# The 64-token layer-1 matmuls are given a full-width stationary operand, padded with zeros

## The chip, the cores and the metric

The kernel runs on one core of a Trainium2 chip, as one program on one core. The metric is the device time of one execution in microseconds; lower is better. Below, PE is the matrix engine TensorE (PEld its weight loads), DVE is VectorE, ACT is ScalarE, POOL is GpSimd and SP is SyncE, whose queue issues most of the DMAs.

## The reference

There are 64 batches of 64 tokens, 256 features each, and a condition vector of 8 numbers per batch. Four layers follow one another, each with a residual. Layer 0 is a mixture of experts with a shared expert, layer 2 a linear layer with low-rank terms, layer 3 a one-of-eight expert. The change sits in layer 1, in which every batch has a weight matrix of its own, mixed from eight:

```python
def _L1_cond_ref(x, y, weight, mask, bias):
    masked_w = weight * mask[None, :, :]
    w_bot = jnp.einsum('bg,got->bot', y, masked_w)
    return jnp.einsum('bnt,bot->bno', x, w_bot) + bias
...
x = x + _L0_cond_ref(x, cond_8, ...)
x = x + _L1_cond_ref(x, cond_8, ...)
x = x + _L2_cond_ref(x, cond_8, ...)
x = x + _L3_cond_ref(x, cond_8, ...)
```

So a product of layer 1 is 64 tokens x 256 features with a 256 x 256 matrix that no other batch shares.

## The kernel before

Four batches form a unit `n` of the middle part (16 units, `NU`). Two batches share the 128 partitions: batch `j` of a pair has partitions 64j to 64j+63. A tile of 128 x 512 therefore holds four batches, as 2 pairs x 256 features.

The core's time has three parts. First the shared and the routed experts of layer 0 on the early half of the batches, and the mixing of the layer-1 matrices, which go to DRAM (`mixes`). Then, from about 822 us on, a long pipeline that works off the shared expert of the late half (`up_gate_late`, `down_late`) and, woven between its matmuls, layers 1 and 2 of all 16 units. Last, layer 3.

In the pipeline each engine has its order written out by hand, in `unit(k, xset)`; the engines meet only at semaphores. For one unit `n`, PE runs: `turn_x1(n)` (four transposes of the tile `x1` into `side_ps`, line 778), 24 matmuls of `up_gate_late`, `lora(n - 1)` (line 828), `layer1(n)` (line 789), 12 matmuls of `down_late` (lines 668 to 670), `turn_x2(n)` (line 802), 24 matmuls of `up_gate_late`, `base(n)`. Between them ACT copies the transposed tile out of `side_ps` to `X1` (`x1_out`, line 1133); DVE adds the result of layer 1 to `x1` (`mixed_x`, line 1606) and frees `x1`; POOL loads the mixed matrices of a later unit when both halves of `layer1` are done (`load_mix`, line 498).

`layer1(n)` has eight matmuls: 2 pairs x 2 chunks `c` of 128 input features x 2 batches `j`. The stationary operand is one batch's transposed tokens, 128 partitions x 64 columns; the moving operand is that batch's matrix, 128 x 256. The result is 64 partitions x 256, at partitions 64j. Two matmuls that stand next to each other (`j` = 0 and 1) thus write different halves of the partitions. Both operands are plain fp32. Nearly all other matmuls of the kernel are fp32r: their operands were split beforehand into a high and a low part, and one product is written as three matmuls.

PE waits before `layer1` for `x1t_done` (ACT's copy) and for `mix_in` (the matrices' load). The last unit, `n` = 15, stands outside the pipeline: nothing is left to put between its steps.

Of the kernel before, what the change touches and what calls it, by code (L numbers as in the profile page):

```python
# [34 lines left out]
ACT = mybir.ActivationFunctionType  # L35
AX = mybir.AxisListType

P = 128
NB, S, D = 64, 64, 256
E = 8  # L40
DC = D // P
# [17 lines left out]
PIECE = 1024  # L59
# [16 lines left out]
def build(nc, x, xT, cond, condT, w0, w1, mask, b1, w2, b2, w3, b3, out):  # L76
# [3 lines left out]
    with ExitStack() as ctx:  # L80
        def sb(name, shape, dt=F32):
            return ctx.enter_context(nc.sbuf_tensor(name, shape, dt))

        def sem(name):
            return ctx.enter_context(nc.semaphore(name))
# [6 lines left out]
        RS = sb("RS", [P, 4096], F32R)  # L92
        FS = sb("FS", [P, 2560])
        routing = sb("routing", [P, 1720])
        X1 = sb("X1", [P, 2 * D])
        yB = sb("yB", [P, 4 * NB], F32R)[:, :]
        ident = sb("ident", [P, P])
        one = sb("one", [P, 1])
# [28 lines left out]
        diag = acc[:, NB - 1, NB:NB + 4]  # L127
        diag_int = acc[:, NB - 1, NB + 4:NB + 8].bitcast(I32)

        x1t = X1[:, :].rearrange("p (k n) -> p k n", n=P)  # L130
        mats = [Wh[:, MAT + 2 * PIECE * k:MAT + 2 * PIECE * (k + 1)].bitcast(F32) for k in range(2)]
        rsplit = [t[:, SPARE + 768:SPARE + 1024] for t in (Wh, Wl)]
        x2h, x2l = (Wl[:, MAT + 2 * D * k:MAT + 2 * D * (k + 1)] for k in range(2))
# [37 lines left out]
        side_ps = bank[4]  # L171
# [22 lines left out]
        tables_ready = sem("tables_ready")  # L194
        raw_in = [sem(f"raw_in{k}") for k in range(NRAW)]
        split_step = sem("split_step")
        l2_split, split3 = sem("l2_split"), sem("split3")
        primed, up_pre, gate_pre, out_pre = sem("primed"), sem("up_pre"), sem("gate_pre"), sem("out_pre")
        biases_in, biases_added = sem("biases_in"), sem("biases_added")
        diag_step, diag_ready = sem("diag_step"), sem("diag_ready")  # L200
# [7 lines left out]
        x1t_done, l1_done = sem("x1t_done"), sem("l1_done")  # L208
# [166 lines left out]
        def _(pool):  # L375
# [25 lines left out]
            def split(k, at, done, first):  # L401

                hi, lo = Wh[:, at:at + PIECE], Wl[:, at:at + PIECE]
                pool.tensor_tensor(hi, raw[:, k, :], ones_like(PIECE), ALU.mult).then_inc(done, 1)  # L404
                pool.wait_ge(done, first + 1)
                pool.tensor_tensor(lo, raw[:, k, :], hi.bitcast(F32), ALU.subtract).then_inc(done, 1)  # L406
                pool.wait_ge(done, first + 2)
# [22 lines left out]
            for n in range(WPIECES):  # L430
                m, k = n // 2, n // 2 % 2
# [65 lines left out]
            def load_mix(u, buffer):  # L497
                pool.dma_start(mats[buffer], mixes[bass.ds(u, 1)].rearrange("a p n -> p (a n)"))\  # L498
                    .then_inc(mix_in[buffer], 16)
# [2 lines left out]
            pool.wait_ge(down_done, 2 * S1)  # L502
            load_mix(0, 0)
            load_mix(1, 1)
            pool.wait_ge(raw_in[2], at_raw[2] + 16)
            split(2, L2AT, l2_split, 0)
            with pool.Fori(1, UL - 1) as k:
# [42 lines left out]
        def _(pe):  # L550
# [35 lines left out]
            def load_expert(g):  # L586
                return pe.value_load(turn0[0:1, bass.ds(g - S0, 1)], min_val=0, max_val=E - 1)
# [54 lines left out]
            def up_gate_shared(g, xset, q, slot=0):  # L642
                n2 = 2 * g + q
                if q == 0:
                    pe.wait_ge(xl_done, g + 2)
                pe.wait_ge(hid_done, n2 - 1)
                for ps, part, done in ((gate_ps[q % 2], 0, gate_done), (up_ps[q % 2], 1, up_done)):
                    for j in range(2):
                        blocks = [quarter_at(q, part, slot) + c * 512 + j * P for c in range(DC)]
                        dst = ps[:, 2 * P * j:2 * P * (j + 1)].rearrange("p (g n) -> p g n", g=2)  # L650
                        mm = product(dst, [(Wh[:, at:at + P], Wl[:, at:at + P],
                                            two_groups(xset, 0, c), two_groups(xset, 1, c))
                                           for c, at in enumerate(blocks)])
                    mm.then_inc(done, 1)
# [104 lines left out]
            def token(k):  # L759
                return S1 + 2 * k  # L760

            def up_gate_late(k, xset, q):
                up_gate_shared(token(k), xset, q, slot=1)

            def down_late(k, q, first=False):
                if first:
                    down_shared(token(k), q, outs=pair_out_ps, slot=1, out_free=acc_done, freed=S1 - 1)
                else:
                    down_shared(token(k), q, outs=pair_out_ps, slot=1, out_free=x1_done, freed=2 * k + 1)

            def turn_x1(n, first=False):
                pe.wait_ge(x1_done, n + 1)
                if first:
                    pe.wait_ge(hl_done, 2 * S1 - 1)
                else:
                    pe.wait_ge(z_done, n)
                for c in range(4):
                    mm = pe.transpose(chunk(side_ps, c), chunk(x1, c), ident[:, :])
                mm.then_inc(t1_done, 1)

            def layer1(n, buffer):
                pe.wait_ge(x1t_done, n + 1)
                pe.wait_ge(mix_in[buffer], 8 * (n - buffer) + 16)
                for pair in range(2):
                    for c in range(DC):
                        m = mats[buffer][:, PIECE * c:PIECE * (c + 1)].rearrange("p (q b r) -> p b q r", q=8, b=4)
                        for j in range(2):
                            ps = side_ps[S * j:S * (j + 1), D * pair:D * (pair + 1)].rearrange("p (q r) -> p q r", q=8)
                            mm = pe.matmul(ps, x1t[:, 2 * pair + c, S * j:S * (j + 1)], m[:, 2 * pair + j],  # L789
                                           start=(pair == 0 and c == 0), stop=(c == DC - 1), skip_group_check=True)  # L790
                    mm.then_inc(l1_done, 1)

            def turn_x2(n, first=False):
# [44 lines left out]
            last = load_expert(S1 - 1)  # L838
# [7 lines left out]
            down_late(0, 0, first=True)  # L846
            turn_x1(0, first=True)
            up_gate_late(0, 0, 3)
            layer1(0, 0)
            down_late(0, 1)  # L850
            turn_x2(0, first=True)
# [3 lines left out]
            def unit(k, xset, last=False):  # L855

                n = 2 * k - 1
                down_late(k - 1, 2)
                turn_ranks(n - 1)
                turn_x1(n)  # L860
                up_gate_late(k, xset, 1)
                lora(n - 1)
                layer1(n, 1)
                down_late(k - 1, 3)
                turn_x2(n)
                up_gate_late(k, xset, 2)
                base(n)

                down_late(k, 0)
                turn_ranks(n)  # L870
                turn_x1(n + 1)
                up_gate_late(k, xset, 3)
                lora(n)
                layer1(n + 1, 0)
                down_late(k, 1)
                turn_x2(n + 1)
                if not last:
                    up_gate_late(k + 1, 1 - xset, 0)
                base(n + 1)
# [93 lines left out]
            with pe.Fori(0, G3 // NGATHER - 1) as ring:  # L973
                for k in range(NGATHER):
                    i, q = NGATHER * ring + 4 + k, (4 + k) % NGATHER
# [7 lines left out]
        def _(act):  # L983
# [27 lines left out]
            def hidden_hi_shared(h, n2):  # L1011
                act.wait_ge(hid_done, n2 + 1)
                act.wait_ge(down_done, n2 - 1)
                act.activation(hh[h], hid[h], ACT.Copy).then_inc(hh_done, 1)
# [93 lines left out]
            def gelu_late(k, q):  # L1108
                gelu(q % 2, 2 * (S1 + 2 * k) + q)

            def hidden_hi_late(k, q):
                hidden_hi_shared(q % 2, 2 * (S1 + 2 * k) + q)

            def split_unit(k, xset):
                for p in range(2):
                    split_x(S1 + 2 * k + p, p, free=2 * (S1 + 2 * k - 2), xset=xset)
# [13 lines left out]

            def x1_out(n):
                act.wait_ge(t1_done, n + 1)
                act.activation(X1[:, :], side_ps[:, :], ACT.Copy).then_inc(x1t_done, 1)

            def x2_hi(n):
                act.wait_ge(t2_done, n + 1)
# [15 lines left out]
            cross_over(0, 0, first=True)  # L1152
            gelu_late(0, 2)
            hidden_hi_late(0, 1)
            x1_out(0)
            split_unit(1, 1)
            gelu_late(0, 3)
# [7 lines left out]
            def unit(k, xset, last=False):  # L1165

                n = 2 * k - 1
                ranks_hi(n - 1)
                x1_out(n)
                hidden_hi_late(k, 0)  # L1170
                gelu_late(k, 1)
                hidden_hi_late(k, 1)
                x2_hi(n)
                cross_over(n + 1, UE - 1 + k)
                if not last:
                    split_unit(k + 1, 1 - xset)
                gelu_late(k, 2)

                ranks_hi(n)
                x1_out(n + 1)  # L1180
                hidden_hi_late(k, 2)
                gelu_late(k, 3)
                hidden_hi_late(k, 3)
                x2_hi(n + 1)
                cross_over(n + 2, NU - 1 if last else k + 1)
                if not last:
                    gelu_late(k + 1, 0)
# [622 lines left out]
```

## Time and profile before

| | us |
|---|---|
| median of 3 runs | 1273.12 |
| lowest and highest | 1268.97, 1274.07 |
| the profiled execution's own time | 1274.07 |
| its span in the trace | 1272.4 |
| PE busy in the span | 1224.9 (96%) |
| DVE, ACT, POOL busy | 643.9 (51%), 476.4 (37%), 476.5 (37%) |

The profile is of one execution, and that one has the highest of the three times. A matmul's record goes on until its result is written, so records of successive matmuls overlap, and the distance between their starts is what one costs. A plain fp32 matmul that is no transpose leaves two records. Granted clock is the share of TensorE's full speed that the chip allowed.

### The profile page before, as it was taken

The numbers are of one execution on the slowest core, as the hardware profiler recorded it, in microseconds if no ns is written. First come the engines' busy times: TensorE is split into PE (matmuls) and PEld (weight loads), VectorE is DVE, ScalarE is ACT, GpSimd is POOL, SyncE is SP. The second block draws the span as 40 slices with busy tenths as digits, with TensorE's granted clock in tenths as the row PEclk, the third lists the DMA queues.
The fourth block names the chain that finished last, engine by engine and source line by source line (L and its number), as shares of the span: only waits on it lengthen the run. The fifth ranks groups of instructions, "written<-read, shape, count | busy, mean of one in ns | idle before, by whom it ended". The sixth has DMA issues, their size and how long they took to land.

```text
span 1272.4 us, 29091 instructions
## 1 busy us (share of the span) xinstructions
PE 1224.9 (96%) x8000; PEld 1096.2 (86%) x8001; DVE 643.9 (51%) x1126; ACT 476.4 (37%) x889; POOL 476.5 (37%) x313
## 2 busy tenths in 40 slices
PE   7987999999999999999999999999999995999998
PEld 6987998888888888888888888999999984887787
DVE  6777575445445455454545454465555542433333
ACT  4354532232322223222322223343344332655554
POOL 2265589307144053260808260010000007888200
PEclk9998999999999999999999999999999997999999
DMA  7258993202112022130313120032233246444211
GB/s 216 61 171 246 278 266 92 67 12 81 47 46 82 14 64 62 33 95 16 95 33 95 44 68 15 19 146 92 99 105 118 85 146 209 148 131 142 64 49 41
DMA packets 130996, 123.82 MB, mean 97 GB/s; under 512 B 64512, under 2 KB 114944, under 8 KB 128896
## 3 DMA queue, kind: packets, MB, share of 16 engines
q1 hardware_dynamic: 114960, 56.56, 16.5%
q0 software_dynamic: 15984, 66.59, 16.1%
q8 instruction: 30, 0.49, 0.2%
q14 instruction: 22, 0.18, 0.0%
HBM read 97.42 MB, written 25.69 MB: 97 GB/s over the span
## 4 chain that ended last, share of the span: by engine, by line
PE 84%; POOL 4%; SPq 4%; DVE 3%; issue 3%; DMA 2%; ACT 1%; POOLq 0%; ACTq 0%; DVEq 0%
PE bank L572 14%; PE bank L573 14%; PE bank L574 14%; PE bank L925 6%; PE bank L624 5%; PE bank L626 5%; PE bank L625 5%; PE bank L609 5%; PE bank L946 3%; PE bank L789 2%; PE bank L668 2%; PE bank L670 1%; PE bank L669 1%; SPq L350 1%; POOL Wl L406 1%
## 5 line engine op out<-in xcount | busy, mean ns | idle before, releaser
L1443 DVE TENSOR_TENSOR FS<-bank,FS 128x512 f32<-128x512 f32 x200 | 138.1, 690 | 273.8 <-PE bank L574 237.5
L404 POOL TENSOR_TENSOR Wh<-raw,one 128x1024 fp32r<-128x1024 f32 x79 | 150.3, 1902 | 316.6 <-PE bank L626 283.4
L1002 ACT ACTIVATE FS<-bank 128x512 f32<-128x512 f32 x200 | 119.5, 597 | 328.7 <-PE bank L574 328.4
L572 PE MATMUL bank<-Wh,RS 128*128 (+1 forms) x576 | 227.0, 394 | 4.7 <-DVE Wl L1533 2.6
L573 PE MATMUL bank<-Wl,RS 128*128 (+1 forms) x576 | 226.5, 393 | 0.0
L574 PE MATMUL bank<-Wh,RS 128*128 (+1 forms) x576 | 225.0, 391 | 0.0
L406 POOL TENSOR_TENSOR Wl<-raw,Wh 128x1024 fp32r<-128x1024 f32 x79 | 191.1, 2419 | 6.2
L624 PE MATMUL bank<-Wh,RS 128*128 (+1 forms) x576 | 174.1, 302 | 0.1
L626 PE MATMUL bank<-Wh,RS 128*128 (+1 forms) x576 | 162.2, 282 | 0.0
L625 PE MATMUL bank<-Wl,RS 128*128 (+1 forms) x576 | 162.0, 281 | 0.0
L1009 ACT ACTIVATE RS<-bank 128x512 fp32r<-128x512 f32 x144 | 86.2, 599 | 172.8 <-PE bank L609 172.8
L572 PE MATMUL bank<-RS,Wh 128*128 128x256 f32 x448 | 130.9, 292 | 0.0
L572 PEld LDWEIGHTS bank<-Wh,RS 128*128 128x128 f32 x576 | 109.1, 189 | 24.5 <-DVE Wl L1533 3.0
L574 PEld LDWEIGHTS bank<-Wh,RS 128*128 128x128 f32 x576 | 108.6, 189 | 23.8
L573 PE MATMUL bank<-RS,Wh 128*128 128x256 f32 x448 | 128.3, 286 | 0.0
L574 PE MATMUL bank<-RS,Wl 128*128 128x256 f32 x448 | 128.2, 286 | 0.0
L573 PEld LDWEIGHTS bank<-Wl,RS 128*128 128x128 f32 x576 | 109.1, 189 | 17.2
L1447 DVE TENSOR_TENSOR RS<-bank,RS 128x512 fp32r<-128x512 f32 x144 | 99.5, 691 | 36.1 <-ACT RS L1009 36.0
L624 PEld LDWEIGHTS bank<-Wh,RS 128*128 128x128 f32 x576 | 109.2, 190 | 0.4 <-issue 0.4
L625 PEld LDWEIGHTS bank<-Wl,RS 128*128 128x128 f32 x576 | 109.4, 190 | 0.0
L626 PEld LDWEIGHTS bank<-Wh,RS 128*128 128x128 f32 x576 | 109.0, 189 | 0.0
L498 POOL DMA_DIRECT2D Wh<-mixes x16 | 8.5, 533 | 257.8 <-PE bank L789 171.6
(193 smaller groups left out, 2360.5 us busy)
## 6 DMA issues: line engine op xcount, KB each, us to landing
raw<-in_w POOLq DMA_DIRECT2D x87, 512.0 KB, 4.2
mixes<-acc SPq DMA_DIRECT2D x16, 1024.0 KB, 10.8
Wh<-mixes POOLq DMA_DIRECT2D x16, 1024.0 KB, 5.1
FS<-in_xT SPq DMA_DIRECT2D x200, 64.0 KB, 2.3
acc<-in_b SPq DMA_DIRECT2D x8, 640.0 KB, 6.2
acc<-x SPq DMA_DIRECT2D x72, 64.0 KB, 2.2
out_rows<-FS SPq DMA_DIRECT2D x72, 64.0 KB, 2.0
acc<-in_x SPq DMA_DIRECT2D x32, 128.0 KB, 2.9
```

Of the source, the lines that this page charges most:

```text
L404: pool.tensor_tensor(hi, raw[:, k, :], ones_like(PIECE), ALU.mult).then_inc(done, 1)
L406: pool.tensor_tensor(lo, raw[:, k, :], hi.bitcast(F32), ALU.subtract).then_inc(done, 1)
L572: pe.matmul(ps, ah, bh, start=(i == 0), stop=False)
L573: pe.matmul(ps, ah, bl, start=False, stop=False)
L574: mm = pe.matmul(ps, al, bh, start=False, stop=(i == n - 1))
L624: pe.matmul(ps, chunk(hh[h], c), wh, start=(h == 0 and c == 0), stop=False)
L625: pe.matmul(ps, chunk(hh[h], c), wl, start=False, stop=False)
L626: mm = pe.matmul(ps, chunk(hl[h], c), wh, start=False, stop=(h == 1 and c == 3))
L1002: act.activation(gl[h], gate_ps[h][:, :], ACT.Gelu_apprx_tanh).then_inc(gelu_done, 1)
L1009: act.activation(hh[h], turn_ps[h][:, :], ACT.Copy).then_inc(hh_done, 1)
L1443: TT(hid[h], up_ps[h][:, :], gl[h], ALU.mult).then_inc(hid_done, 1)
L1447: TT(hl[h], turn_ps[h][:, :], hh[h].bitcast(F32), ALU.subtract).then_inc(hl_done, 1)
```

## The change

The tile `X1` grows from 512 to 768 columns, four blocks of 192: 64 columns of batch 0, 64 columns of zeros, 64 columns of batch 1. POOL writes the zeros once, after it has issued the first two loads of mixed matrices, and a new semaphore `pads_made` holds PE and ACT until that is done. ACT's copy now writes around the zeros, as two instructions of 128 x 4 x 64. A matmul of layer 1 takes 128 columns of the block as its stationary operand: columns 0 to 127 (batch 0, then zeros) or 64 to 191 (zeros, then batch 1). Its result is 128 partitions wide and the two batches are summed in PSUM; the zeros add nothing to the other batch's half. The loops over `c` and `j` change places. There are eight matmuls as before.

```diff
-        X1 = sb("X1", [P, 2 * D])
+        X1 = sb("X1", [P, 3 * D])
...
-        x1t = X1[:, :].rearrange("p (k n) -> p k n", n=P)
+        x1p = X1[:, :].rearrange("p (k n) -> p k n", n=192)
...
             load_mix(0, 0)
             load_mix(1, 1)
+            pool.memset(x1p[:, :, S:2 * S], 0.0).then_inc(pads_made, 1)
             pool.wait_ge(raw_in[2], at_raw[2] + 16)
             split(2, L2AT, l2_split, 0)
...
                 for pair in range(2):
-                    for c in range(DC):
-                        m = mats[buffer][:, PIECE * c:PIECE * (c + 1)].rearrange("p (q b r) -> p b q r", q=8, b=4)
-                        for j in range(2):
-                            ps = side_ps[S * j:S * (j + 1), D * pair:D * (pair + 1)].rearrange("p (q r) -> p q r", q=8)
-                            mm = pe.matmul(ps, x1t[:, 2 * pair + c, S * j:S * (j + 1)], m[:, 2 * pair + j],
-                                           start=(pair == 0 and c == 0), stop=(c == DC - 1), skip_group_check=True)
+                    for j in range(2):
+                        for c in range(DC):
+                            m = mats[buffer][:, PIECE * c:PIECE * (c + 1)]
+                            ps = side_ps[:, D * pair:D * (pair + 1)].rearrange("p (q r) -> p q r", q=8)
+                            first, last = j == 0 and c == 0, j == 1 and c == DC - 1
+                            mm = pe.matmul(ps, x1p[:, 2 * pair + c, S * j:S * j + P],
+                                           m.rearrange("p (q b r) -> p b q r", q=8, b=4)[:, 2 * pair + j],
+                                           start=first and pair == 0, stop=last, skip_group_check=True)
                     mm.then_inc(l1_done, 1)
...
             up_gate_late(0, 0, 3)
+            pe.wait_ge(pads_made, 1)
             layer1(0, 0)
...
             def x1_out(n):
                 act.wait_ge(t1_done, n + 1)
-                act.activation(X1[:, :], side_ps[:, :], ACT.Copy).then_inc(x1t_done, 1)
+                for j in range(2):
+                    src = side_ps.rearrange("p (k j s) -> p k j s", k=4, j=2)[:, :, j, :]
+                    op = act.activation(x1p[:, :, P * j:P * j + S], src, ACT.Copy)
+                op.then_inc(x1t_done, 1)
...
             hidden_hi_late(0, 1)
+            act.wait_ge(pads_made, 1)
             x1_out(0)
```

PE's instructions at unit 0, before: the last of `up_gate_late`, then `layer1`, then `down_late`. The shapes are those of the result.

```order
L574 MATMUL bank<-RS,Wl 128x256
L789 MATMUL bank<-Wh,X 64x256 [waits mix_in0,x1t_done]
L789 MATMUL bank<-Wh,X 64x256 x7
L668 MATMUL bank<-Wh,RS 128x256 [waits hl_done]
L669 MATMUL bank<-Wl,RS 128x256
L670 MATMUL bank<-Wh,RS 128x256
```

And in the changed kernel, at the same place (its line 791 is the old line 789, its lines 669 to 671 the old 668 to 670):

```order
L575 MATMUL bank<-RS,Wl 128x256
L791 MATMUL bank<-Wh,X 128x256 [waits mix_in0,x1t_done,pads_made]
L791 MATMUL bank<-Wh,X 128x256 x7
L669 MATMUL bank<-Wh,RS 128x256 [waits hl_done]
L670 MATMUL bank<-Wl,RS 128x256
L671 MATMUL bank<-Wh,RS 128x256
```

Nothing has moved on PE; the eight results are 128 partitions wide and not 64, and the first of unit 0 has one more semaphore. On ACT, the copy at the same unit before, with what stands around it (line 1002 is `gelu_late`, 1014 `hidden_hi_late`, 996 the split of the next tokens):

```order
L1002 ACTIVATE FS<-bank 128x512 [waits hid_done,gate_done]
L1014 ACTIVATE RS<-FS 128x512 [waits down_done,hid_done]
L1133 ACTIVATE X<-bank 128x512 [waits t1_done]
L996 ACTIVATE RS<-FS 128x256 [waits up_done,xraw_in0]
L996 ACTIVATE RS<-FS 128x256 [waits up_done,xraw_in1]
```

And in the changed kernel (line 1139 is the old 1133):

```order
L1006 ACTIVATE FS<-bank 128x512 [waits hid_done,gate_done]
L1018 ACTIVATE RS<-FS 128x512 [waits down_done,hid_done]
L1139 ACTIVATE X<-bank 128x4x64 [waits t1_done,pads_made]
L1139 ACTIVATE X<-bank 128x4x64
L1000 ACTIVATE RS<-FS 128x256 [waits up_done,xraw_in0]
```

ACT's order is that of before, with one copy of 128 x 512 turned into two of 128 x 4 x 64.

## Rows read from the trace of the kernel before

**Rows 1.** The page, busy time by engine: us, share of the span, instructions.

```profile
PE 1224.9 (96%) x8000; PEld 1096.2 (86%) x8001; DVE 643.9 (51%) x1126; ACT 476.4 (37%) x889; POOL 476.5 (37%) x313
```

**Rows 2.** Windows of PE: length, PE busy (records), granted clock, DMA share, GB/s.

```profile
847.00:1036.00 189.00, 189.00 (x1505) 1.00 0.30 103
1036.00:1057.00 21.00, 16.71 (x112) 0.92 0.53 160
```

**Rows 3.** Waits of PE, 832 to 1060: total us, times, longest.

```profile
PE bank L572 <- DVE Wl L1617: 2.8, 2, 2.0
PE bank L802 <- DVE routing L1606: 0.8, 1, 0.8
PE bank L789 <- ACT X L1133: 0.7, 1, 0.7
```

**Rows 4.** Chain of waits, 900 to 935: start, us on the chain, instruction.

```profile
904.83 0.72 PE bank L828 x6
905.54 1.88 PE bank L789 x16
907.42 0.32 PE bank L668
...
909.05 0.44 PE bank L802 x4
...
920.12 1.88 PE bank L789 x16
```

**Rows 5.** Groups of PE by shape: partitions*columns, moving operand, records | busy us, mean ns.

```profile
L573 PE MATMUL bank<-RS,Wh 128*128 128x256 f32 x448 | 128.3, 286 | 0.0
...
L789 PE MATMUL bank<-Wh,X 128*64 128x256 f32 x256 | 31.2, 385 | 0.7 <-ACT X L1133 0.7
...
L573 PE MATMUL bank<-Wl 128*128 128x384 f32 x64 | 21.6, 338 | 0.0
...
L564 PE MATMUL bank<-routing 64*1 64x136 f32 x2 | 0.4, 273 | 0.1
L565 PE MATMUL bank<-routing 64*1 64x72 f32 x2 | 0.3, 222 | 0.0
```

**Rows 6.** Windows of 0.02 us, line 789 alone: records then in flight (x), clock.

```profile
905.47:905.49 0.02, 0.02 (x2) 0.02 (x2) 1.00 0.00 0
...
906.42:906.44 0.02, 0.02 (x4) 0.02 (x2) 1.00 0.00 0
```

**Rows 7.** Timeline of PE, 600 to 604 (512 moving columns, fp32r): start, us.

```profile
600.52 0.39 PE L573 MATMUL bank<-Wl,RS 128*128 x1
600.75 0.39 PE L574 MATMUL bank<-Wh,RS 128*128 x1
```

**Rows 8.** Groups of ACT by shape.

```profile
L1106 ACT ACTIVATE RS<-bank 128x256 fp32r<-128x256 f32 x36 | 13.8, 385 | 12.3 <-PE bank L910 12.3
...
L1133 ACT ACTIVATE X<-bank 128x512 f32<-128x512 f32 x16 | 9.6, 599 | 5.3 <-PE bank L778 4.1
```

**Rows 9.** Timeline of ACT, 916 to 920.

```profile
916.57 0.60 ACT L1133 ACTIVATE X<-bank 128x512 f32<-128x512 f32 x1
```

**Rows 10.** Groups of POOL.

```profile
L388 POOL MEMSET ident<- 128x128 f32 x1 | 0.2, 194 | 0.0
```

**Rows 11.** Timelines of POOL and ACT, 815 to 850.

```profile
825.27 1.04 POOL L498 DMA_DIRECT2D Wh<-mixes  x2 [71.45 <-PE bank L626]
...
829.76 0.60 ACT L1133 ACTIVATE X<-bank 128x512 f32<-128x512 f32 x1 [1.21 <-PE bank L778]
```

**Rows 12.** Timeline, 1048 to 1058, the last unit.

```profile
1051.22 0.60 ACT L1133 ACTIVATE X<-bank 128x512 f32<-128x512 f32 x1 [2.61 <-PE bank L778]
...
1051.87 1.95 PE L789 MATMUL bank<-Wh,X 128*64 128x256 f32 x16 [0.69 <-ACT X L1133]
...
1053.87 0.69 DVE L1606 TENSOR_TENSOR routing<-bank,routing 128x512 f32<-128x512 f32 x1 [2.73 <-PE bank L789]
```

**Rows 13.** Windows: PE, PEld, DVE, ACT, POOL busy; then granted clock, DMA share, GB/s.

```profile
1044.20:1047.70 3.50, 3.50 (x16) 3.50 (x16) 0.44 (x2) 0.00 (x0) 0.00 (x0) 0.51 0.54 212
1064.70:1078.40 13.70, 6.66 (x17) 4.85 (x17) 0.60 (x2) 5.02 (x8) 12.14 (x8) 0.50 0.51 167
```

More of the change, by code:

```diff
@@ L196, in build @@
         split_step = sem("split_step")
-        l2_split, split3 = sem("l2_split"), sem("split3")
+        pads_made, l2_split, split3 = sem("pads_made"), sem("l2_split"), sem("split3")
         primed, up_pre, gate_pre, out_pre = sem("primed"), sem("up_pre"), sem("gate_pre"), sem("out_pre")
```

## The prediction, made before the changed kernel was run

> **What bounds the kernel now.** I read the busy times first, then the windows of the stretch that the change touches, then PE's waits, then the chain of waits through one unit. PE is busy for 96% of the span [rows 1]. Layer 1 runs 16 times between 832 and 1054 us. From 847 to 1036 us PE is busy for 189.00 of 189.00 us, at the full clock of 2.4 GHz [rows 2]. The reader is to see that no engine can help or hurt there except by what PE itself has to do. All that PE waits for others from 832 to 1060 us is a few microseconds, and each of these waits is at the end, in or next to the last unit [rows 3]. The chain runs through PE alone from one layer 1 (905.54) to the next (920.12): 14.58 us a unit [rows 4]. So what a layer 1 costs PE more or less is paid 15 times in full; the sixteenth is a chain of its own.
>
> **What a layer 1 costs before.** Its 16 records take 1.88 us of the chain. The matmul behind it takes 0.32, where the six of line 828 ahead of it take 0.72, that is 0.12 each; so 0.20 us is lost on going back to full-width matmuls [rows 4]. Together 2.08 us.
>
> **Why two of them run at once.** Eight matmuls, 16 records: two records a matmul (256 for the 128 of the kernel). How long does one record keep the array? Records of fp32r grow from 286 to 338 ns between 256 and 384 moving columns, 0.41 ns a column, one column per cycle at 2.4 GHz. The plain fp32 records of lines 564 and 565 grow from 222 to 273 ns between 72 and 136 columns, 0.80 ns a column: two cycles each. A record of line 789 (256 columns, plain fp32) lasts 385 ns, 99 more than an fp32r record of as many columns, so it too goes over its columns twice [rows 5]. That is 512 cycles, 0.213 us, and 16 of them one after the other would need 3.41 us. They take 1.88. So they overlap. Two are in flight in the first 0.02 us, when a sequence would have one; in the middle there are four, each 0.385 us long, so one starts every 0.10 us or so [rows 6], where a sequence would allow one in 0.213. I read the two as the two batches `j`: they use different columns of the array and write different partitions. This is the choice on which the forecast rests, since the trace doesn't say which of the matmuls a record belongs to.
>
> The Trainium skill says the same in "TensorE: Matmul & The Clock Gate", Part 3, packing small matmuls: matmuls that address different column groups of the array run concurrently. By that rule the padding, which makes each matmul address all columns, gives the concurrency up; rows 6 agree with it.
>
> **The change, part by part.**
>
> *Layer 1 in the pipeline.* There are still 16 records of 256 columns. Each now fills the array, so none can run beside another. I price a record from both sides. The low side is 512 cycles, 0.213 us. The high side is an fp32r matmul that streams 512 columns: 600.52 to 600.75, 0.23 us from start to start [rows 7]. I take 0.216, near the low side, as line 789 is itself plain fp32: its eight pairs in 1.88 us, with the start of the first and the end of the last in it, leave no more than 0.235 a pair, and some of that is the change of width. 16 x 0.216 = 3.46 us (3.41 to 3.68). The 0.20 us behind it goes, as there is no narrow matmul to come back from: the four full-width transposes of line 802 (0.44 us) are followed by no such stretch. If it stays, add 0.20. So +3.46 - 2.08 = +1.38 a unit, with ends 3.41 - 2.08 = +1.33 and 3.68 + 0.20 - 2.08 = +1.80. Fifteen units: **+20.7 us** (+20.0 to +27.0).
>
> A page speaks for the change here: "TensorEngine Tiling (Array Packing)", Tiling Modes, in the Trainium skill, says that changing the tiling mode drains the engine. Row 4's 0.32 beside 0.12 agrees that something like this is paid. By that rule alone, with width costing nothing, the change would gain; that is the first rival below.
>
> *The weight loads.* They are of 128 columns instead of 64. PE's fp32r matmuls load 128 columns each and start every 0.12 us [rows 4]; a record of 0.216 us hides that. I take nothing; if it isn't hidden, the 3.68 of above covers it.
>
> *ACT's copy.* One instruction of 599 ns becomes two of 128 x 256; the nearest row, from a PSUM bank, has 385 ns [rows 8]. Two are 0.77, so +0.17 us, between 0 (they overlap) and +0.3 (the strided form is slower). In the pipeline it is hidden: the copy ends at 917.17 and its layer 1 starts at 920.12 [rows 9, 4], 2.9 us later. ACT stands at 37% [rows 1]; what is queued behind the copy is `hidden_hi_late`, for a `down_late` that stands behind the now longer layer 1. Only in the last unit, where PE waits for the copy [rows 3], does it count.
>
> *DVE and POOL behind layer 1.* `mixed_x` takes 0.69 us [rows 12] and is needed by `turn_x2` after 12 matmuls of `down_late`, 1.44 us at 0.12. That cover doesn't change, only both shift. `load_mix` is issued later by the same shift, two units ahead of its use.
>
> *The zeros.* A memset of 128 x 128 takes 0.194 us [rows 10]; this one has twice the columns, at most 0.39. POOL comes to it at 826.31, after two loads issued from 825.27 on, and ACT needs it at 829.76 [rows 11]. 3 us are to spare, so neither new wait holds. Behind it in POOL's queue the split of layer 2's weights moves by 0.4; it is first needed by DVE behind the first `mixed_x`, which waits for the longer layer 1. Nothing; without that cover 0.4 us, once.
>
> *The last unit.* It is serial: copy 1051.22, layer 1 from 1051.87, DVE at 1053.87 [rows 12]. Layer 1's 1.95 us from first start to last end becomes 15 x 0.216 + 0.385 = 3.63, +1.68. With ACT's +0.17: **+1.85 us** (+1.6 to +2.3).
>
> **Sum.** +20.7 + 1.85 = +22.5 us. The profiled execution took 1274.07 us: its span of 1272.4 and 1.7 around it. 1274.07 + 22.5 = 1296.6. That execution is the highest of three runs; from their median, 1273.12, the same sum is 1295.6. I take **1296 us**, +1.8%.
>
> **The clock.** PE runs at half clock (1.2 GHz) from 1044.2 to 1047.7, after its idle time in the last pipelined unit, and from 1064.7 to 1078.4, after it has idled for the last unit's chain [rows 13]. With everything 21 us later these may come out shorter or longer. The first costs about half of its 3.5 us, 1.7; the second holds 6.66 us of PE work, of which half, 3.3, is its price. So the clock can move the sum by some 3 us to either side. PE's idle time in this stretch grows by 1.8 us only.
>
> **Rivals.**
>
> *Width is free.* A record's pace could be set by something that doesn't depend on the columns of the stationary operand, and the two records in flight could be the two halves of one matmul, which would run together at full width too. For it: the trace doesn't name the matmul of a record. Against it: 512 cycles each and two at a time need either two sets of columns or twice the array. It would give 16 records in 1.88 us as now, or 16 x 0.108 = 1.73, and save the 0.20: -0.20 to -0.35 a unit, x 16 = -3 to -6 us, 1267 to 1270. Not slower. It decides if a layer 1 stays under 2.08 us on the chain.
>
> *The full price and more.* Records at the fp32r pace of 0.23 and the 0.20 kept: +1.80 x 15 + 2.3 = +29, 1302.
>
> *Some of it is absorbed.* If all of PE's idle time from 1036 to 1057 us, 21.00 - 16.71 = 4.3 us [rows 2], were taken up by what layer 1 grows: 1292. Against it: each of them is behind a layer 1 in the same chain, not beside it.
>
> *It doesn't do what it says.* Were full-width records still overlapped by half of their time, it would be 16 x 0.16 = 2.6 us a layer 1, +0.5 a unit, 1281. No row speaks for it.
>
> **How the numbers follow.** Forecast (pairs lost, 1291 to 1301): 0.82. Absorbed in part, 1292 or so, is within that range and I give it 0.03. Full price and more: 0.06. Width free: 0.06. Half overlapped: 0.03. A difference from no change can be told from about 0.5%, 6.4 us: 1266.8 to 1279.5. Slower: 0.82 + 0.03 + 0.06 + 0.03 = 0.94, less 0.02 for what I haven't seen, 0.92. Same: 0.06, of the width-free case, most of it. Faster: 0.02. The range of 1290 to 1301 holds the forecast with its bounds (+20.0 + 1.6 - 3 from the median, +27 at the top less the kept drain) and leaves out the other cases, less than 0.2.
>
> **What would show it.** Right: the line of layer 1 (791 after) has 256 records at 128*128, two and not four of them in flight in its middle, 3.4 to 3.5 us on the chain; the matmul behind it takes 0.12 again; the units are 15.9 to 16.0 us apart; the memset ends by 827; PE's waits stay as in rows 3. Wrong: records of layer 1 that still start two at a time, or units still 14.6 apart (width is free); a stretch of more than 0.12 behind layer 1, or more than 0.22 a record (the price is higher); new waits of PE on ACT's copy or on POOL.

## The result, and the profile after

The changed kernel takes 1292.49 us (median of 4 runs, 1291.98 to 1293.43), beside 1272.9 us (4 runs, 1268.97 to 1274.07) for the kernel before. The ratio is 1.0161, with a 95% interval of 1.0138 to 1.0183: slower, by 17.6 to 23.3 us of 1272.9. Forecast were 1296 us, 1290 to 1301, and slower.

First the busy times of the changed kernel, in the form of [rows 1]. PE has 21.4 us more, in as many records. ACT and POOL have less than a microsecond more. DVE's 7.4 us less isn't the change's: in e2 below, the same kernel but for the order of eight matmuls, DVE has 643.8.

```profile
span 1290.1 us, 29109 instructions
...
PE 1246.3 (97%) x8000; PEld 1125.5 (87%) x8001; DVE 636.5 (49%) x1126; ACT 477.2 (37%) x905; POOL 477.1 (37%) x314
```

Second, the group of layer 1 by shape (its line is now 791), which answers to the L789 row of [rows 5]: still 256 records with 256 moving columns, and one lasts as long as before. But the group's busy time is 57.9 us and not 31.2. That is the whole effect in one row: the same records, less on top of each other.

```profile
L791 PE MATMUL bank<-Wh,X 128*128 128x256 f32 x256 | 57.9, 379 | 0.7 <-ACT X L1139 0.7
```

Third, the chain of waits through one unit (start, us on the chain), as in [rows 4]. Layer 1 takes 3.45 us instead of 1.88, and the next layer 1 is 15.94 us later (909.13 to 925.07) instead of 14.58.

```profile
908.41 0.72 PE bank L831 x6
909.13 3.45 PE bank L791 x16
...
925.07 3.45 PE bank L791 x16
```

In a window of 0.02 us in the middle of that layer 1 (line 791 alone; records in flight in brackets) there are two records, where [rows 6] has four:

```profile
910.80:910.82 0.02, 0.02 (x2) 0.02 (x1) 1.00 0.00 0
```

The waits of PE between 830 and 1085 us are those of [rows 3], to the tenth of a microsecond and with nothing new from ACT or POOL:

```profile
PE bank L573 <- DVE Wl L1625: 2.8, 2, 2.0
PE bank L805 <- DVE routing L1614: 0.8, 1, 0.8
PE bank L791 <- ACT X L1139: 0.7, 1, 0.7
```

And the last unit, on the timeline of all engines, to be read against [rows 12]:

```profile
1066.96 0.66 ACT L1139 ACTIVATE X<-bank 128x256 f32<-128x256 f32 x2 [2.61 <-PE bank L779]
...
1067.68 3.72 PE L791 MATMUL bank<-Wh,X 128*128 128x256 f32 x16 [0.75 <-ACT X L1139]
1071.43 0.69 DVE L1614 TENSOR_TENSOR routing<-bank,routing 128x512 f32<-128x512 f32 x1 [4.56 <-PE bank L791]
```

ACT's two copies take 0.66 where one took 0.60; from ACT's start to DVE's start it is 4.47 us, before 2.65: +1.82.

### The profile page after: what moved, and what is told of

The parts are those of the page before. It is cut to its first block, busy times and chain, and to the rows that moved or that the text cites. A ratio compares the mean times of both kernels' runs of the same rounds, so it can differ in the third digit from the quotient of the medians.

```text
span 1290.1 us, 29109 instructions
## 1 busy us (share of the span) xinstructions
PE 1246.3 (97%) x8000; PEld 1125.5 (87%) x8001; DVE 636.5 (49%) x1126; ACT 477.2 (37%) x905; POOL 477.1 (37%) x314
## 4 chain that ended last, share of the span: by engine, by line
PE 83%; POOL 10%; DVE 2%; issue 2%; DMA 1%; ACT 1%; POOLq 0%; SPq 0%; ACTq 0%; DVEq 0%
PE bank L573 15%; PE bank L574 15%; PE bank L575 15%; PE bank L625 5%; PE bank L627 5%; PE bank L626 5%; PE bank L610 5%; POOL Wl L406 4%; PE bank L791 4%; POOL Wh L404 3%; PE bank L929 3%; PE bank L950 2%; PE bank L671 2%; PE bank L670 2%; PE bank L669 2%
```

## The experiments

The theory is that a narrow matmul (64 columns of the array) runs beside one in the other 64 columns, and that the padding gives this up. The main rivals: width alone sets the price; the new order of the loops does; the copy, the zeros and the waits do. Each edit below is against the kernel before or the changed one, as said. The kernel before ran again beside each group of experiments: 1272.4 us (19 runs) beside e1 to e4, 1270.84 (7 runs) beside e5 to e7. The ratios are to these.

### e1: narrow matmuls, the loops in the new order

Against the kernel before:

```diff
-                    for c in range(DC):
-                        m = mats[buffer][:, PIECE * c:PIECE * (c + 1)].rearrange("p (q b r) -> p b q r", q=8, b=4)
-                        for j in range(2):
+                    for j in range(2):
+                        for c in range(DC):
+                            m = mats[buffer][:, PIECE * c:PIECE * (c + 1)].rearrange("p (q b r) -> p b q r", q=8, b=4)
```

> The kernel before with one edit: the loops over c and j in layer 1 change places, stationary operands stay 64 columns wide, no padding. Theory (two matmuls run at once only if neighbours use different column groups): four records of one batch now stand in a row, so only the ones at a change of batch can overlap (3 of 16, and nothing overlaps within a batch): about 13 to 16 x 0.216 = 2.8 to 3.5 us a layer 1 plus the 0.2 us behind it, +0.9 to +1.6 a unit, 1287 to 1297 us. Rival (the two records in flight are the two halves of one matmul, or width alone sets the price): the order doesn't matter, 1.88 us as before, 1273 us.

Measured: 1272.82 us, ratio to before 1.0007 (0.9991 to 1.0022). No change; my expectation missed. On the chain, layer 1 takes 0.05 us more than before, and the 0.32 behind it is as it was:

```profile
905.15 1.93 PE bank L789 x16
907.07 0.32 PE bank L668
```

So the order of the loops costs next to nothing: 0.05 us a layer 1. It also didn't decide between the two readings of a pair of records: either the pair is the two halves of one matmul (the rival), or the array takes a matmul for its other columns although others stand ahead of it. That made e4 and e5 the ones to look at.

### e2: padded matmuls, the loops in the old order

Against the changed kernel, only the loops over `c` and `j` are changed back.

> The changed kernel with the loops over c and j back in the order of before; operands stay padded to 128 columns. Theory: full-width matmuls can't overlap in any order, 16 records at 0.216, 1292 us within 0.3%. Rival (the new order of the loops costs the time, not the padding): back to 1273 us.

Measured: 1292.55 us, ratio to before 1.0171 (1.015 to 1.0191), as the changed kernel; layer 1 again has 3.45 us of the chain. As expected: at full width the order doesn't matter either.

```profile
910.58 3.45 PE bank L791 x16
914.03 0.12 PE bank L669
```

### e3: the copy, the zeros and the waits, with the narrow matmuls

Against the changed kernel:

```diff
-                            mm = pe.matmul(ps, x1p[:, 2 * pair + c, S * j:S * j + P],
-                                           m.rearrange("p (q b r) -> p b q r", q=8, b=4)[:, 2 * pair + j],
-                                           start=first and pair == 0, stop=last, skip_group_check=True)
+                            mm = pe.matmul(ps, x1p[:, 2 * pair + c, P * j:P * j + S], m[:, 2 * pair + j],
+                                           start=(pair == 0 and c == 0), stop=(c == DC - 1), skip_group_check=True)
```

with `ps` and the loops of before.

> The changed kernel's tile of 768 columns, zeros, new waits and ACT's copy in two pieces, but the eight narrow matmuls of before in their order (64 columns, reading around the zeros). Theory: all of this is hidden save 0.15 us in the last unit, so 1273 us within 0.3%, layer 1 at 1.88 us. Rival (copy or waits carry part of the loss): 1275 to 1285 us, with PE waiting for ACT in line 1139 or POOL.

Measured: 1271.61 us, ratio 0.9995 (0.9983 to 1.0006). As expected: all that the change does outside PE is hidden, to within the interval (2.2 us less to 0.8 more). Layer 1 is at 1.88 us again, with the copy in two pieces:

```profile
904.10 1.88 PE bank L790 x16
905.98 0.32 PE bank L669
```

### e4: narrow matmuls, all in one half of the columns

Against the kernel before:

```diff
-                            ps = side_ps[S * j:S * (j + 1), D * pair:D * (pair + 1)].rearrange("p (q r) -> p q r", q=8)
+                            ps = side_ps[0:S, D * pair:D * (pair + 1)].rearrange("p (q r) -> p q r", q=8)
...
-                                           start=(pair == 0 and c == 0), stop=(c == DC - 1), skip_group_check=True)
+                                           start=(pair == 0 and c == 0 and j == 0), stop=(c == DC - 1), skip_group_check=True)
```

> The kernel before with all eight matmuls of layer 1 writing partitions 0 to 63, so both batches of a pair are summed there and the other half keeps what the transposes left (the output of layer 1 is not that of the reference). Order and 64-column width as before. Theory: neighbours share a column group, no overlap, 16 x 0.216 = 3.45 us and 0.2 to 0.3 us of change of width: 3.7 us, +1.6 a unit, about 1297 us. Rival (width sets the price): 1.88 us, 1273 us.

Measured: one run, 1298.09 us, beside 1272.4 for the kernel before. The same stationary operands of 64 columns, the same order and the same moving operands; only the half of the columns that the second batch uses is another, and with it the half of the partitions that it writes. Layer 1 takes 3.60 us of the chain (the second row counts records in flight in 0.02 us of its middle):

```profile
915.17 3.60 PE bank L789 x16
918.77 0.32 PE bank L668
```

```profile
917.00:917.02 0.02, 0.02 (x2) 0.02 (x1) 1.00 0.29 102
```

This is the run that decides. Its single time has no interval, but it is 21 us above the highest of the 19 runs of before, and the chain shows where they are. Width can't be the price, since it is narrow and slow. And a pair of records can't be the halves of one matmul, since these halves are here as before and yet run one after the other. What e4 lacks is the second group of columns, and with it the overlap is gone. Nor is it that two matmuls which add to the same result must wait for each other. Pair 0 and pair 1 write different places of the bank. 3.60 is 16 x 0.216 and 0.15 for the change to narrow matmuls (see e6), so the step from one pair to the other is no shorter than the rest. One thing stays open: the half of the array's columns and the half of the partitions written change together, here and in every other run, so no run tells which of the two a matmul has to itself.

### e5: narrow matmuls, all of batch 0 first

Against the kernel before:

```diff
-                for pair in range(2):
-                    for c in range(DC):
-                        m = ...
-                        for j in range(2):
+                for j in range(2):
+                    for pair in range(2):
+                        for c in range(DC):
+                            m = ...
...
-                    mm.then_inc(l1_done, 1)
+                        if j == 1:
+                            mm.then_inc(l1_done, 1)
```

> The kernel before with all four matmuls (eight records) of batch 0 of both pairs first, then all four of batch 1, 64 columns wide; both increments of l1_done behind the last of each pair in the second half. e1 showed that a matmul of the other column group starts although two of its neighbour's group, still waiting, stand ahead of it. Theory (each column group takes its matmuls on its own, as far ahead as eight records): still pairs, layer 1 at 1.9 to 2.0 us, 1273 us within 0.3%. Rival (the look ahead reaches about the four records of e1): the second group starts late, 10 to 14 steps of 0.216 us, 2.3 to 3.0 us a layer 1, 1279 to 1290 us.

Measured: 1286.51 us, ratio 1.0117 (1.0094 to 1.014). The rival was right: the look ahead, that is, how many waiting records of one half are passed over to serve the other, is short. Layer 1 takes 2.79 us of the chain:

```profile
909.46 2.79 PE bank L789 x16
912.25 0.32 PE bank L668
```

Windows of 0.02 us in it (records in flight in brackets), early, in the middle, and near the end:

```profile
909.80:909.82 0.02, 0.02 (x2) 0.00 (x0) 1.00 0.00 0
910.60:910.62 0.02, 0.02 (x4) 0.02 (x2) 1.00 0.00 0
911.80:911.82 0.02, 0.02 (x2) 0.00 (x0) 1.00 0.91 307
```

Two in flight is one after the other, four is two at a time. 2.79 us are 12.9 steps of 0.216: twelve, and a rest of 0.2 us as the other narrow forms have (1.88 in place of eight steps, 1.73). If the records of batch 1 began only with the last of batch 0's eight, there would be fifteen; if they began at once, eight. Twelve means that they begin after four. In e1, where only three records of batch 0 stand between its first and batch 1's first, 1.93 us leave room for eight steps alone, so there they begin at once. So here the other columns are served past three records that wait, and not past seven; four to six weren't tried. What limits it isn't shown by these runs.

The Trainium skill says, in "TensorE: Matmul & The Clock Gate", Part 3, that matmuls start and end strictly in program order. Here the measurement differs for the starts: in e5 four are in flight at 910.60, 1.2 us after the first, when fewer than eight steps of 0.216 have gone by and batch 0 alone would have two.

### e6: one pair padded, one narrow

The changed kernel, with pair 1 in the narrow form of e3.

> The changed kernel with only pair 0 padded; pair 1 uses the narrow matmuls, behind it. Theory (loss is overlap given up, and a fixed price for a change of width): 8 records at 0.216 and 4 pairs at 0.216, with 0.09 to 0.15 ahead of the narrow ones and 0.20 behind: 1.73 + 0.86 + 0.3 = 2.9 to 2.95 us, +0.85 a unit, 1285 to 1286 us. Rival (the loss is from the changed form as such, all or nothing): 1273 or 1292 us.

Measured: 1285.28 us, ratio 1.0109 (1.0088 to 1.0129), where 1285 to 1286 was expected. The chain has the terms of the sum one by one: the padded half, the narrow half with the step down to it, the step back.

```profile
910.89 1.73 PE bank L792 x8
912.62 1.01 PE bank L800 x8
913.63 0.32 PE bank L669
```

1.73 is 8 x 0.216. 1.01 is 4 x 0.216 and 0.15 for the change to narrow; 0.32 - 0.12 = 0.20 is the change back.

### e7: padded matmuls in fp32r

Against the changed kernel:

```diff
-        X1 = sb("X1", [P, 3 * D])
+        X1 = sb("X1", [P, 3 * D], F32R)
...
-        mats = [Wh[:, MAT + 2 * PIECE * k:MAT + 2 * PIECE * (k + 1)].bitcast(F32) for k in range(2)]
+        mats = [Wh[:, MAT + 2 * PIECE * k:MAT + 2 * PIECE * (k + 1)] for k in range(2)]
```

and a `bitcast(F32)` at the load and the memset.

> The changed kernel with tokens and matrices of layer 1 taken as fp32r: one record of one sweep per matmul, so layer 1 loses the low parts of both operands (less precise than before). Theory (the price of the padded form is two records of two sweeps, 1024 cycles a matmul): eight records at 0.12 us, 0.96 us a layer 1, no stretch behind, -1.1 a unit against before, so about 1256 us. Rival (the padded form has a cost that doesn't depend on the sweeps, its weight loads of zeros or its access pattern): 1262 us or more.

Measured: 1254.12 us, ratio 0.9862 (0.9833 to 0.9891). It beats both kernels, by leaving out the low parts of layer 1's operands. Its layer 1 has 128 records instead of 256, and 0.96 us on the chain:

```profile
910.88 0.96 PE bank L791 x8
```

That is 8 x 0.12, what every other full-width fp32r matmul of 256 columns costs. So zeros in the stationary operand have no price of their own; the price of the padded form is its plain fp32 records, two a matmul at 0.216 each. Against before, 2.08 - 0.96 = 1.12 a unit over 15 units is 16.8 us, and the ratio makes it 17.5 of 1270.84 (13.9 to 21.2).

## Why the prediction came out as it did

*PE bounds the stretch, and each microsecond is paid 15 times.* Right. From 847 to 1052 us PE is busy for all of the 205 us, and the period grew by 15.94 - 14.58 = 1.36 us, forecast 1.38.

*Two records run at once, one for each half of the columns.* Right, and this was the choice that the trace of before left open. e4 settles it. My picture of how they come together was too narrow, though: e1's expectation took it that only neighbours can overlap, and e1 showed that they needn't be neighbours.

*The price of a padded record, 0.216 us between 0.213 and 0.23.* Right: 3.45 / 16 = 0.216. The rows bounded it only by 0.213 and 0.235, and 0.216 was a choice near the low end; that it is exact is in part luck. The stretch of 0.20 behind a narrow layer 1 was only one part of what the change of width costs; e6 shows another 0.15 ahead of the narrow records, which in the sum was part of the 1.88.

*ACT's copy in the last unit, +0.17.* This term was mis-sized: two pieces take 0.66 us on the timeline and one took 0.60, so +0.06. A row of 385 ns for one instruction had been counted twice, but two in a row overlap. The last unit came to +1.82 for a forecast +1.85 all the same, by luck, because layer 1 there takes 3.72 us from first start to last end instead of the 3.63 of the forecast.

*DVE, POOL, the zeros: nothing.* Right: the waits are unchanged, and e3, which has all of them, doesn't differ from before. The memset took 0.33 us, for at most 0.39.

*The sum, +22.5 us, was 2.9 us too high for the medians (1292.49 - 1272.9 = 19.6).* The terms as measured give almost the forecast: 15 x 1.36 + 1.82 = 22.2. From the start of the first layer 1 to the start of the last unit's transposes (line 802, 805 after), the profiled executions took 222.1 us before (832.5 to 1054.6) and 243.0 after (829.2 to 1072.2): +20.9. Of the 1.3 us between 20.9 and 22.2, the clock explains what is missing: before had a stretch at half clock at 1044.2 [rows 13], and so a mean granted clock of 0.92 from 1036 to 1057 [rows 2]. At the same place of the program neither the changed kernel, where it comes some 17 us later, nor e3 has one. Below are the changed kernel, then e3 (the first number after the records is the granted clock):

```profile
1052.00:1074.00 22.00, 18.23 (x111) 1.00 0.57 174
```

```profile
1036.00:1057.00 21.00, 16.26 (x115) 1.00 0.66 211
```

With before's matmuls, e3 takes 220.6 us (831.1 to 1051.7) from layer 1 to the last unit's transposes: 1.5 us less than before, where the prediction priced this stretch of clock at 1.7. Against that, the changed kernel has +22.4. The narrow e1 and the padded e2 repeat this: 222.8 us with such a stretch at half clock, 243.0 without. And ahead of layer 1, where both kernels are the same, before's profiled execution had another half-clock stretch, at 13.4 us:

```profile
13.40:16.80 3.40, 3.40 (x9) 0.50 0.67 171
```

The changed kernel is at full clock there:

```profile
13.40:16.80 3.40, 3.40 (x18) 1.00 0.59 138
```

Its first layer 1 starts at 829.2 instead of 832.5 us. The clock isn't the whole of these 3.3 us: 3.4 us at half clock cost some 1.7 (an estimate, half of them). Over the nine profiled kernels this start lies between 829.2 and 833.6, and e4, which has no such stretch there either, has the latest. What else moves it stays open. So the two profiled executions differ by -3.3 us ahead of layer 1, +20.9 in it and about 0 behind it, 17.7 in the spans. The forecast had named the clock as worth 3 us to either side, but put its centre where before's own profile had it.

*The rivals.* Width is free: out by e4. Full price and more: out, a record is 0.216 and the stretch behind is gone. Absorbed: out, the waits are the same. That the change doesn't do what it says: out, two in flight in place of four.

## What to carry to other kernels

Two 64-column matmuls that write different halves of the partitions can run at the same time (here plain fp32, 256 moving columns). Zeros that widen them to 128 columns cost nearly twice the time (3.45 us for 1.88), even though the number of records and their durations stay the same; they save only the 0.20 us of going back to full width. To see this in a profile, divide a group's busy time by its records, or count records in flight, and don't go by the mean duration. On an engine that is busy for all of a stretch, such a difference can be multiplied by the number of times it is paid: here the measured terms add up to 22.2 us, the profiled stretch shows 20.9 and the medians 19.6. Of the gap, 1.5 us is a half-clock stretch that only the profiled execution of before had; single executions differ by a few microseconds, so the last 2 or 3 us of such a sum can't be read from one profile.

## What the runs showed of the hardware

- Narrow matmuls overlap also when their neighbours in the program use the same columns: e1's order costs 0.05 us a layer 1. With four records of one half ahead of the other half the overlap is nearly whole, with eight it begins after four (2.79 us in e5 for 1.88).
- Going from full width to narrow costs 0.15 us (e6; in e4 the same rest over 16 x 0.216), and back 0.20 us (before, e1 and e3 to e6). Narrow in one half of the columns alone is the slowest form run here, 3.60 us and the 0.20 behind it (e4).
- Plain fp32 costs 0.432 us (2 x 0.216, the changed kernel) for a full-width matmul of 256 columns, fp32r 0.12 (e7).
